# The 0/1 spread matrix of the attention tiles, built on ScalarE in two passes

## The diff under test

The first pass takes |node - partition index| and writes it in `spread`; the second takes relu(1 - that) in place, which is 1 where the two are equal and 0 elsewhere. The first pass stands behind the first two relus of a step, the second behind the second pair of evictions. VectorE's build is gone; one small operation on VectorE makes the negated index ahead of the steps.

```diff
+        other = sb("other", [P, 1])
 ...
             def _(act):
                 act.preload_act_table(ACT.Exp)
-                act.wait_ge(ready, 2)
+                act.wait_ge(ready, 5)
 ...
+                def measure_spread(i):
+                    act.wait_ge(nodes_in[i % 2], 16 * (i // 2 + 1))
+                    if i >= 2:
+                        act.wait_ge(expanded, PAIRS * (i - 1))
+                    act.activation(spread[:, i % 2, :], nodes[:, i % 2, :], ACT.Abs, bias=other[:, 0:1], scale=1.0)\
+                       .then_inc(distance_built, 1)
+
+                def mark_spread(i):
+                    act.wait_ge(distance_built, i + 1)
+                    act.activation(spread[:, i % 2, :], spread[:, i % 2, :], ACT.Relu, bias=g.ones[:, 0:1], scale=-1.0)\
+                       .then_inc(spread_built, 1)
 ...
+                measure_spread(0)
+                mark_spread(0)
                 for s in range(BATCHES + 3):
                     if s < BATCHES:
                         positive(PAIRS * s)
                         positive(PAIRS * s + 1)
+                    if s + 1 < BATCHES:
+                        measure_spread(s + 1)
                     if s >= 3:
                         evict(QUADS * (s - 3), 0)
                     if 1 <= s <= BATCHES:
                         raise_scores(s - 1)
                     if s >= 3:
                         evict(QUADS * (s - 3), 1)
+                    if s + 1 < BATCHES:
+                        mark_spread(s + 1)
                     if s < BATCHES:
                         positive(PAIRS * s + 2)
 ...
             def _(dve):
-                dve.wait_ge(ready, 4)
-
-                def build_spread(i):
-
-                    dve.wait_ge(nodes_in[i % 2], 16 * (i // 2 + 1))
-                    if i >= 2:
-                        dve.wait_ge(expanded, PAIRS * (i - 1))
-                    dve.tensor_scalar(spread[:, i % 2, :], nodes[:, i % 2, :], g.part_index[:, 0:1], None, ALU.is_equal)\
-                       .then_inc(spread_built, 1)
+                dve.tensor_scalar(other[:], g.part_index[:], -1.0, None, ALU.mult).then_inc(ready, 1)
+                dve.wait_ge(ready, 5)
 ...
-                build_spread(0)
 ...
                         product(PAIRS * s + 1)
                         reduce_quad(QUADS * s)
-                    if s + 1 < BATCHES:
-                        build_spread(s + 1)
                     if new:
                         product(PAIRS * s + 2)
```

More of the change, by code:

```diff
@@ L1588, in attention @@
     weighed, hot_built, summed, evicted = sem("weighed"), sem("hot_built"), sem("summed"), sem("evicted")
+    distance_built = sem("distance_built")
     states_stored = [sem(f"states_stored{k}") for k in range(2)]
```

## The program it belongs to

```python
h = (x @ W.T).reshape(n, H, D)
h_src, h_dst = h[src], h[dst]
alpha = einsum('ehd,hd->eh', h_src, a_src) + einsum('ehd,hd->eh', h_dst, a_dst)
enc = relu(edge_attr @ edge_W.T + edge_b).reshape(-1, H, D)
alpha = alpha + sum(enc * h_dst, axis=-1)
alpha = where(alpha >= 0, alpha, 0.2 * alpha)
ex = exp(alpha - segment_max(alpha, dst)[dst])
attn = ex / maximum(segment_sum(ex, dst)[dst], 1e-10)
out = segment_sum(h_src * attn[..., None], dst).reshape(n, H * D) + bias
```

## Baseline

| what | value |
|---|---|
| time, median of 3 runs | 3558.25 us (3555.26 to 3558.35) |
| profiled execution: its own time | 3555.57 us |
| profiled execution: span | 3553.7 us |
| attention steps, about | 2410 to 2970 us |
| 2600 to 2700 us: PE / DVE / ACT / POOL busy | 96.32 / 98.42 / 51.48 / 77.44 us |
| 2600 to 2700 us: granted TensorE clock | 1.00 |
| ACT idle in 2600 to 2800 us ahead of the evictions (L1851) | 56.4 us |
| build of `spread` on DVE (L1900), each | 0.744 us, 52 times |

### Its profile

One profiled execution on the slowest core, in us unless ns is written; L12 is line 12 of the kernel. 1 busy time (PEld: TensorE's weight loads), 2 busy tenths in 40 slices (PEclk: granted clock), 3 DMA queues, 4 the chain that ended last, 5 costly groups with the idle time before them and its releaser, 6 DMA issues. The chain is left out here.

```text
span 3553.7 us, 36263 instructions
## 1 busy us (share of the span) xinstructions
PE 1892.7 (53%) x10027; PEld 1425.9 (40%) x10027; DVE 1663.2 (47%) x3659; ACT 786.0 (22%) x2278; POOL 2004.5 (56%) x2054
## 2 busy tenths in 40 slices
PE   3470002920000590000346999937999997359995
PEld 3230001510000340000246999934555554359995
DVE  4334444343333653333482000058999996542223
ACT  2113440100000210000022333323555553111110
POOL 2777776677776677777621222207777773313331
PEclk9555555555555655555657999978999998579997
DMA  4666665576666367666413123137888874235424
GB/s 115 202 204 204 202 206 185 174 228 203 204 203 206 106 199 249 206 206 206 162 53 116 36 85 130 56 115 219 243 239 244 243 244 151 82 110 173 133 86 133
DMA packets 261328, 600.50 MB, mean 169 GB/s; under 512 B 54656, under 2 KB 147165, under 8 KB 261071
## 3 DMA queue, kind: packets, MB, share of 16 engines
q0 software_dynamic: 94688, 260.18, 25.6%
q1 hardware_dynamic: 141500, 313.51, 24.5%
q10 hardware_dynamic: 25011, 25.36, 2.9%
HBM read 341.66 MB, written 258.21 MB: 169 GB/s over the span
## 5 line engine op out<-in xcount | busy, mean ns | idle before, releaser
L1297 POOL DMA_INDIRECT sb_layer_state<-dram_table,sb_src_at x1176 | 1148.8, 977 | 439.1 <-issue 438.2
L1335 DVE SCALAR_TENSOR_TENSOR sb_layer_state<-sb_layer_state,sb_keep_neg 128x256 f32<-128x256 f32 x1173 | 570.1, 486 | 916.5 <-DMA sb_layer_state<-dram_table,sb_src_at 840.6
L1683 POOL DMA_INDIRECT sb_att_at_src<-dram_head_table,sb_tile_src x416 | 441.5, 1061 | 211.0 <-issue 211.0
L2503 PEld LDWEIGHTS ps_L_ffn_h<-sb_new,sb_L_ffn_w_in 128*128 128x128 f32 x3840 | 450.4, 193 | 9.7 <-issue 1.9
L2503 PE MATMUL ps_L_ffn_h<-sb_new,sb_L_ffn_w_in 128*128 128x128 f32 x3840 | 451.6, 276 | 2.4 <-ACT sb_new L2547 2.4
L1434 PE MATMUL ps_layer_y<-sb_ident,sb_layer_state 128*128 128x128 f32 x6 | 2.1, 448 | 839.9 <-DVE sb_layer_state L1335 839.9
L2653 POOL DMA_INDIRECT dram_L_ffn_rows_out<-sb_new,sb_L_ffn_place x120 | 118.2, 985 | 493.3 <-DVE sb_new L2600 282.2
L1434 PEld LDWEIGHTS ps_layer_y<-sb_ident,sb_layer_state 128*128 128x128 f32 x6 | 0.9, 203 | 840.9 <-DVE sb_layer_state L1335 840.9
L2515 PE MATMUL ps_L_ffn_o<-sb_L_ffn_w_out,sb_new 128*128 128x256 f32 x1408 | 323.4, 379 | 0.0
L2515 PEld LDWEIGHTS ps_L_ffn_o<-sb_L_ffn_w_out,sb_new 128*128 128x128 f32 x1408 | 258.3, 190 | 30.3
L1287 ACT COPY sb_layer_x_t<-ps_layer_x 128x256 f32<-128x256 f32 x75 | 27.9, 373 | 980.8 <-PE ps_layer_x L1447 980.8
(11 more groups left out here) (390 smaller groups left out, 2998.3 us busy)
## 6 DMA issues: line engine op xcount, KB each, us to landing
dram_states<-sb_layer_state SPq DMA_DIRECT2D x165, 896.0 KB, 4.4
dram_head_states<-sb_cur SPq DMA_DIRECT2D x52, 1088.0 KB, 5.4
sb_L_ffn_w_in<-in_L_ffn_w_dram SPq DMA_DIRECT2D x38, 512.0 KB
sb_layer_state<-dram_table,sb_src_at POOLq DMA_INDIRECT x1176, 3.1
sb_att_nodes<-dram_tile_nodes SPq DMA_DIRECT2D x52, 256.0 KB, 6.5
sb_L_ffn_w_in<-in_L_ffn_W_dram SPq DMA_DIRECT2D x11, 1024.0 KB
sb_L_ffn_w_out<-in_L_ffn_W_dram SPq DMA_DIRECT2D x11, 1024.0 KB
sb_L_ffn_w_out<-in_L_ffn_w_dram SPq DMA_DIRECT2D x19, 512.0 KB
```

The lines of the kernel that those rows point to most:

```text
L1297: pool.indirect_dma_start(out=state[:, c % U, :], out_offset=None, in_=table, in_offset=bass.IndirectOffsetOnAxis(ap=g.src_at[:, c:c + 1], ...
L1335: dve.scalar_tensor_tensor(out=state[:, c % U, :], in0=state[:, (c - 1) % U, :], scalar=g.keep_neg[:, c:c + 1], in1=state[:, c % U, :], op ...
L1683: pool.indirect_dma_start(out=at_src[:, t % SLOTS, :], out_offset=None, in_=table, in_offset=bass.IndirectOffsetOnAxis(ap=g.tile_src[:, t: ...
L2503: last = pe.matmul(ps_h[:, s, (j * HC + c) * P:(j * HC + c + 1) * P], w_in[:, k, j, half, c * P:(c + 1) * P], row_t[:, s, half * P:(half + ...
```

## Forecast, written ahead of the run

Bound by a loop of store, list landing, ScalarE's first pass and evictions: 13.7 us per step, or 12.6, taken as 13.1 instead of 10.83. 47 steps add 108 us, the first matrix some 2: 3670 us, range 3622 to 3712.

## Timing with the edit

The kernel now needs 7.4% more time.

| kernel | time, median | against before |
|---|---|---|
| before | 3556.76 us (3553.98 to 3558.35) | |
| changed | 3818.8 us (3815.52 to 3822.31) | ratio 1.0738, 95% interval 1.0719 to 1.0756 |

The change costs 262 us. It is slower, as forecast, but by more than twice the 112 us forecast, and outside the range.

The account below looks back on a forecast made before the run.

Parts of the forecast that it names:

- where the wait arises: Attention steps, ScalarE behind the second relu: asks for the node list at 2711.2, landing near 2714.7, so stands some 3.5 us.
- the passes fit in ScalarE's idle time: Attention steps: ScalarE idles 1.66 us where the first pass goes; a pass takes about 1.0 us, and both would fit.
- The second pass was said to cost little: ScalarE, second pass of a step: its stand costs little, since evictions behind it already wait for sums; no size given.
- from first eviction to next store: Attention steps, stretch from a step's first eviction to the next store: taken as 5.77 us.
- The sum: Period of an attention step: store to list 0.43, landing 6.5, first pass 1.0, first eviction to store 5.77, together 13.7 us.
- the landing would come down: Node list load: gated GpSimd gathers less, so landing may fall from 6.5 towards 5.4 us, making a step 12.6 us.
- The other side: Attention steps: lists land early enough, TensorE's wait for scores ends, saving 18 us, so 3540 us; chance of faster 0.05.

## Looking back

### Why the prediction had the wait and missed the clock

**The main cause.** The changed kernel takes 3818.8 instead of 3556.76 us because ScalarE asks for the node list right behind the second relu of a step, while the list, issued only behind the store of the step before, lands about 3.7 us later. ScalarE works in order, so the evictions, and with them the next store and the next list, wait as well: a loop of 16.19 us per step where the step took 10.83. The changed kernel with the list issued ahead of the store, and nothing else altered, took 3543.63 us. The kernel before with nothing but ScalarE's wait for the list added took 3754.28 us. With TensorE's clock held at full by matmuls without use, a step took 13.9 us and the kernel 3711.74: so of the 5.36 us per step some 3.1 are the loop at full clock, and some 2.3 come from TensorE's clock, which falls when the loop makes TensorE stand.

**Right: where the wait arises.** The prediction laid the time at which the list lands beside the time at which ScalarE would ask for it and expected a stand of some 3.5 us in each step; the profile after has 178.2 us in 48 steps, 3.71 each.

**Right: the passes fit in ScalarE's idle time.** With the list issued ahead of the store and both passes at their places a step took 10.40 us, and ScalarE idled 0.27 us behind the first pass. The size of a pass was taken as 1.0 us and is 1.15; in the loop the first pass holds the first eviction back by 1.06 us (2706.64 to 2707.70). The second pass was said to cost little, and with the clock held the stretch that it stands in took 5.76 us, as before. The Trainium skill, "ScalarE: Activation LUTs", section "Rules for kernel authors", gives about 0.3 us for each activation with a pointer bias and about 0.83 ns per element; that makes an estimate of 1.15 us for 1024 elements, and the trace agrees.

**Wrong, and the step that took the time out of the range: from first eviction to next store.** The sum took 5.77 us for this stretch, as before the change, and had no term for TensorE's clock. After the change the stretch was 8.22 us in one step, 8.76 in the next (2723.67 to 2732.43), and 8.3 on average over the steps. It holds TensorE's work, and that ran at a granted clock of 0.50, the lower of the clock's two levels (1.2 GHz), from 2708.12 to 2712.90. Before, the granted clock was 1.00, 2.4 GHz, from 2500 us to the end of the steps. Now TensorE stood 3.71 and 3.35 us in the two steps read (165.4 us in all, about 3.5 in each of 47), and the granted clock averaged 0.81 to 0.83. The matmuls right behind the stand took 2.18 us instead of 1.18, 0.60 instead of 0.39, and 2.13 instead of 1.16. That is 2.2 us in these three groups alone. With TensorE kept busy by matmuls without use, the stretch was 5.76 us and the kernel took 3711.74 us, 107 us less than the changed one. That value lies at the upper end of the range given, 3622 to 3712. The Trainium skill, "TensorE: Matmul & The Clock Gate", section "HAM oscillation — how this bites in real kernels", describes this pattern: a loop that waits long enough for data in each round throttles in the wait and starts each round at the half clock. The trace agrees: the granted clock averaged 0.81 to 0.83, and 1.00 in the same stretch once the stand was filled with matmuls.

**Wrong: the landing would come down.** The prediction held that GpSimd, which now has to wait, gathers less while the list is in flight, and that the list lands sooner for it. GpSimd did wait, 5.36 us for VectorE in the step shown, and issued one gather while the list was in flight, where before it issued one about every 1.25 us. Still the list landed in 6.3 us, against 6.5 before, and not in the 5.4 that the prediction thought possible. It landed in 3.9 us once it was not issued right behind the store, and in 3.8 us in the kernel before with that same order, where the gathers ran on. So the store ahead of the list sets most of its landing, and not the gathers. The forecast had taken 13.1 us per step, between 13.7 with the landing as before and 12.6 with the shorter one; these 0.6 us were not there. The full 13.7 us give 135 us over 47 steps, near the 151 us of the kernel with the clock held, whose step took 13.9 us on average. This error alone, 28 us, would have left the time inside the range.

**The other side.** The strongest case against the forecast was that the lists land early enough, and that the freed VectorE saves TensorE 18 us of waiting. The gain was real but hidden by the loop: with the list issued ahead of the store the kernel took 16.6 us less than before (3543.63 against 3560.26), and TensorE was busy 99.64% of the time in the steps.

### What to carry to other kernels

When work moves to another engine, compare, for each operand, the time of asking at the new place with the time of landing, and follow who feeds the load: a load queued behind a store that waits for the engine that is now waiting makes a loop, and its length is the new period. When such a loop makes TensorE stand in every step, its matmuls behind the stand may run at the lower clock, and they lie in the loop as well: here that was some 2.3 us of each step. A load that does not need the work which a store waits for belongs ahead of that store: here that order alone took the kernel from 3818.8 to 3543.63 us.

### What was not expected of the hardware

- In the kernel before with only ScalarE's wait for the list added, a stand of TensorE of 2.55 us was followed by the lower clock: the granted clock was 0.50 from 2715.86 to 2720.40, and the line below, which the window cuts off at its end, has three matmuls in 1.73 us, where four take 1.18 at full clock. In the changed kernel with its stand filled by matmuls, 1.01 us of stand were left, and the matmuls behind them ran at full clock.

```profile
2715.86 1.73 PE L1761 MATMUL ps_att_sum<-sb_new,sb_cur 128*128 128x272 f32 x3 [2.55 <-ACT sb_cur L1851]
```

- A load of 256 KB landed in 6.3 to 6.6 us (medians of four kernels) when it was issued 0.43 us behind a store of 1088 KB from the same engine, and in 3.8 to 3.9 us (two kernels) when it was issued 3.7 us ahead of that store. Whether the order in the queue or the shared bandwidth does it was not separated.
